# A fused attention and mixture-of-experts kernel on one core: third buffer for first weights, routing of two batches in single steps between expert slots

## Chip, cores, metric

One core of a Trainium2 chip. The metric is the device time of one execution in microseconds.

## What is computed

x is 8 batches of 128 channels on 32 x 32 pixels, so 1024 tokens of 128 numbers each.

```python
x = _L0_conv_ref(x, ...)                      # 8-head softmax attention, heads of 16, + x
t = _to_tokens(x)
t = t + _L1_attn_ref(_ln_t(t), Wq, Wk, Wv)    # 0/1 spikes, causal mask of scores > 0.1, times spikes of v
t = t + _L1_ffn_ref(_ln_t(t), Wr, br, W1, b1, W2, b2)
```

The last line is the part that matters here. Of eight experts each token takes one:

```python
route_prob = softmax(xt @ Wr + br); routes = argmax(route_prob); p_max = max(route_prob)
h = gelu(xt @ w1 + bb1)            # 128 -> 512, of the expert
y = h @ w2 + bb2                   # 512 -> 128
out = y where routes == e, times p_max / p_max
```

## The kernel before

Three stages follow each other in one program. `attention_kernel` computes the first attention. `middle_stage` does the spiking attention, the second normalisation and the routing, batch by batch (B = 8). `expert_stage` and `result_stage` share the rest. There is no scheduler: each engine's order is written out in its function, and semaphores hold the engines together.

**Routing of a batch.** Variances of the tokens (`spread`, `variances` on DVE), an inverse root on POOL (`inverse_root`, L1225), normalised tokens in z_all (`normal2` on DVE, `z2_of` on ACT, four tiles of 128 tokens each), their transposes (`turn2` on PE, emptied by ACT), the logits (`logits` on PE), the exponential on ACT, the choice of an expert (`choose`, eight DVE operations on 64 numbers a partition), sums of choices over tokens on PE (`sums`), each token's place among its expert's tokens (`positions`), and last a scatter of the batch's rows of z_all to that place in the DRAM tensor rows_in (`scatter`, POOL, eight indirect DMAs a batch, L1222). DVE's operations depend on each other, so `step` lets each wait for the one before it; what it is given as `beside` is issued between the two.

**Expert slots.** rows_in is cut into tiles of 128 rows of one expert: SLOTS = 71 tiles at most. A table of tiles (`table` on DVE) gives each slot its row in rows_in (slot_row), its expert (slot_expert) and the place of its weights (slot_start). It is made in two parts: slots 0 to 32 once five batches are placed, slots 33 to 70 (`table(1)`) once all are. A slot s goes through these steps:

- SP loads the tile into x_in (L1802, ring of 16). For that it first loads the row numbers of up to 24 slots into registers (L1795). For slot 33 it waits before that for the tails, the table's row numbers and the scatters of the last batches (L1790 to L1794).
- PE transposes it (`turn`, L1827), DVE copies that to xt (`copy_xt`, L1897, two buffers).
[...]
- PE multiplies up (`up`, L1835, eight matmuls), ACT takes Gelu (L1869), PE multiplies down (`down`, L1844, eight), DVE adds the bias into y (`result`, L1903, ring of 16). The y, ps_x and xt of the trace may be called mask or bank, as they lie in tiles of those names.
- POOL scatters y to the tokens' places in rows_tok (`tell`, L1808), which `result_stage` reads back, adds and transposes to the output, from slot 50 on between the slots.

In PE's slot s stand up(s + 1), turn(s + 2), down(s); in DVE's slot s (L1905) weights_of(s + 2), copy_xt(s + 2), result(s).

**The order around the change.** The attention part needs nothing more of PE once batch 7's counts are done, at about 932. Slots 0 and 1 start there, while the choice of batch 6 and nearly all routing of batch 7 are still to do. They are put between the slots: the constants of L1005 and L1006 say ahead of which slot PE does the sums of batch 6 (3), the late transposes of batch 7 (6), its logits (7) and its sums (11), and from which slot on POOL sends one scatter of batch 6 (4) and of batch 7 (13) ahead of each result. DVE's order is L1729 to L1751: a slot stands after each four operations of a choice, and four slots stand inside `table(1)`. The two late transposes share one PSUM bank (LATE_BANK), so the second waits until ACT has emptied the first (L1283).

## Time and profile before

| | us |
|---|---|
| median of three runs | 1108.11 |
| lowest, highest | 1102.11, 1109.21 |
| profiled execution | 1108.51 |
| its span, first to last instruction | 1106.8 |
| PE, DVE, ACT, POOL busy in it | 1060.0, 871.2, 796.3, 332.9 |

Times in the profile count from the span's start. A row of the timeline is one instruction or a group merged: its start, how long, engine, line, operation, output<-inputs, count, and in brackets the idle time of its engine ahead of it and who ended that. PE's rows are modelled at their ends: eight matmuls that start every 0.11 us and show 1.06 us reach 0.17 us into what follows.

### The profile page before, as it was taken

The numbers are of one execution on the slowest core, as the hardware profiler recorded it, in microseconds if no ns is written. First come the engines' busy times: TensorE is split into PE (matmuls) and PEld (weight loads), VectorE is DVE, ScalarE is ACT, GpSimd is POOL, SyncE is SP. The second block draws the span as 40 slices with busy tenths as digits, with TensorE's granted clock in tenths as the row PEclk, the third lists the DMA queues.
The fourth block names the chain that finished last, engine by engine and source line by source line (L and its number), as shares of the span: only waits on it lengthen the run. The fifth ranks groups of instructions, "written<-read, shape, count | busy, mean of one in ns | idle before, by whom it ended". The sixth has DMA issues, their size and how long they took to land. (4 is left out here: it accounts for less than half of the span.)

```text
span 1106.8 us, 23763 instructions
## 1 busy us (share of the span) xinstructions
PE 1060.0 (96%) x8019; PEld 496.1 (45%) x8027; DVE 871.2 (79%) x1972; ACT 796.3 (72%) x1706; POOL 332.9 (30%) x390
## 2 busy tenths in 40 slices
PE   8899999999999999999999999999898997989996
PEld 4222333333233333333323333332357765889995
DVE  5779978988987998898799789899257886564574
ACT  6558777877887887788787788878756743646564
POOL 2531031114105102310510311002632656675543
PEclk9789999999999999999999999999989997999998
DMA  1625005302500620350160043000070112333354
GB/s 56 135 57 150 7 2 122 90 9 65 146 2 1 167 44 2 98 115 1 33 171 9 1 115 78 2 2 20 2 189 11 35 34 62 73 88 83 110 195 139
DMA packets 57693, 75.30 MB, mean 68 GB/s; under 512 B 15225, under 2 KB 33018, under 8 KB 57578
## 3 DMA queue, kind: packets, MB, share of 16 engines
q1 hardware_dynamic: 53224, 64.91, 23.4%
q0 software_dynamic: 4320, 8.89, 2.4%
q8 instruction: 68, 1.11, 0.4%
q14 instruction: 47, 0.39, 0.1%
q10 hardware_dynamic: 34, 0.01, 0.0%
HBM read 46.85 MB, written 26.65 MB: 66 GB/s over the span
## 5 line engine op out<-in xcount | busy, mean ns | idle before, releaser
L857 DVE TENSOR_REDUCE neg_half<-slot 128x1 f32<-128x512 f32 x992 | 618.2, 683 | 87.4 <-PE slot L559 83.6
L734 ACT ACTIVATE probs<-ring 128x512 f32<-128x512 f32 x1024 | 532.9, 602 | 103.2 <-PE ring L590 102.7
L590 PE MATMUL ring<-stack_q,stack_k 50*128 50x512 bf16 (+1 forms) x2048 | 413.9, 382 | 1.8 <-issue 1.8
L559 PE MATMUL slot<-stack_k,stack_q 48*128 48x512 bf16 x1008 | 351.8, 384 | 4.8 <-DVE neg_half L857 3.4
L626 PE MATMUL acc<-probs,v_sb 128*32 128x512 f32 x2048 | 275.4, 610 | 0.0
L590 PEld LDWEIGHTS ring<-stack_q,stack_k 50*128 50x128 bf16 (+1 forms) x2048 | 131.0, 94 | 237.0 <-issue 174.8
L559 PEld LDWEIGHTS slot<-stack_k,stack_q 48*128 48x128 bf16 x1008 | 94.2, 94 | 138.8 <-DVE neg_half L857 92.2
L1869 ACT ACTIVATE mask<-bank,w_of 128x128 f32<-128x128 f32 x284 | 80.8, 368 | 52.3 <-PE bank L1835 51.7
L471 POOL CAST m_parts<-neg_max 128x16 bf16<-128x16 f32 x32 | 6.3, 196 | 343.3 <-DVE neg_max L863 341.2
L1808 POOL DMA_INDIRECT rows_tok<-mask,x_in x71 | 72.1, 1016 | 59.6 <-DVE mask L1903 54.4
L1835 PE MATMUL bank<-xt,w_of 128*128 128x128 f32 x568 | 78.3, 282 | 5.6 <-DVE w_of L1893 4.5
L1844 PE MATMUL bank<-w_sb,mask 128*128 x568 | 75.5, 276 | 0.7 <-ACT mask L1869 0.4
L1222 POOL DMA_INDIRECT rows_in<-z_all,pos x64 | 63.2, 988 | 37.3 <-PE bank L1320 11.4
L1835 PEld LDWEIGHTS bank<-xt,w_of 128*128 128x128 f32 x568 | 70.7, 196 | 8.3 <-DVE w_of L1893 6.1
L1844 PEld LDWEIGHTS bank<-w_sb,mask 128*128 128x128 f32 x568 | 69.1, 192 | 1.6 <-issue 1.3
L626 PEld LDWEIGHTS acc<-probs,v_sb 128*32 128x32 f32 x2048 | 40.5, 108 | 61.3 <-issue 33.5
L487 POOL CAST parts<-full 128x512 bf16<-128x512 f32 x28 | 17.1, 609 | 135.3 <-ACT full L823 135.3
L524 POOL TENSOR_SCALAR xr<-xr,b_sum 128x1024 f32<-128x1024 f32 x8 | 22.7, 2843 | 103.7 <-DMA xr<-in_x 91.1
L1903 DVE TENSOR_TENSOR mask<-bank,b_sb 128x128 f32<-128x128 f32 x71 | 20.6, 290 | 36.4 <-PE bank L1844 36.4
L1437 ACT ACTIVATE mask<-bank 128x512 bf16<-128x512 f32 (+1 forms) x80 | 35.5, 469 | 16.8 <-PE bank L1332 14.9
L1893 DVE COPY w_of<-w_sb 128x516 f32 x71 | 31.6, 445 | 19.3 <-issue 14.1
L1312 PE MATMUL bank<-zt,w_t 128*128 128x512 f32 x64 | 37.5, 681 | 0.6 <-ACT w_t L1457 0.6
(200 smaller groups left out, 1066.9 us busy)
## 6 DMA issues: line engine op xcount, KB each, us to landing
parts_dram<-parts SPq DMA_DIRECT2D x32, 384.0 KB, 4.7
stack_k<-parts_dram SPq DMA_DIRECT2D x32, 192.0 KB, 3.9
stack_q<-parts_dram SPq DMA_DIRECT2D x64, 96.0 KB, 3.5
x_in<-rows_in SPq DMA_DIRECT2D x71, 64.5 KB, 2.4
xp<-in_x SPq DMA_DIRECT2D x8, 512.0 KB, 4.9
xr<-in_x SPq DMA_DIRECT2D x8, 512.0 KB, 3.8
out<-zt SPq DMA_DIRECT2D x16, 256.0 KB, 3.0
stack_k<-parts_dram SPq DMA_DIRECT2D x30, 128.0 KB, 3.4
```

What stands on the lines that cost most here:

```text
L559: return pe.matmul(out[:, :], queries(u, BB, q % 2, ht)[rows, qt * P:(qt + 1) * P], stack_k[u % STACK_BUFS][rows, BB, ht, half * HALF:(hal ...
L590: return pe.matmul(out[:, :], stack_k[s % STACK_BUFS][rows, run, ht, kt * P:(kt + 1) * P], queries(s, run, half, ht)[rows, :], start=run = ...
L626: mm = pe.matmul(acc[32 * h:32 * h + 32, :], v_sb[s // G % 2][:, kt, s % G * HG + h, :], probs[:, j % PROBS, h, :], start=(kt == 0), stop= ...
L734: act.activation(probs[:, j % PROBS, h, :], ring[n % S_BANKS][:, :], ACT.Exp).then_inc(s_empty[n % S_BANKS], 1)
L857: dve.tensor_reduce(neg_half[q % 2][:, half, k:k + 1], slot[n % M_BANKS][:, :], AX.X, ALU.max, negate=True).then_inc(m_empty[n % M_BANKS], 1)
L1222: pool.indirect_dma_start(rows_in, bass.IndirectOffsetOnAxis(ap=pos[:, t:t + 1], axis=0), z_all[:, t, :], None).then_inc(s_sent[sum(b >= n ...
L1312: pe.matmul(out[:, :], w_t[:, s, :], zt[b % 2][:, half * HALF:(half + 1) * HALF], start=True, stop=True).then_inc(s_fill, 1)
L1437: act.activation(mask[b % 2][:, m, lo:hi], bank_of(job)[:, 0:hi - lo], ACT.Sign).then_inc(s_taken["act"], 1)
L1808: pool.indirect_dma_start(rows_tok, bass.IndirectOffsetOnAxis(ap=x_in[:, s % X_RING, C:C + 1].bitcast(U32), axis=0), y[:, s % Y_RING, :], ...
L1835: mm = pe.matmul(ps_h[s % 2][:, k * P:(k + 1) * P], w1_of[:, s % 2, k * P:(k + 1) * P], xt[:, s % 2, :], start=True, stop=True)
L1844: mm = pe.matmul(ps_y[s % 2][:, 0:C], hid_t[:, s % 2, k * P:(k + 1) * P], w2_flat[:, bass.ds(start + k * C, C)], start=(k == 0), stop=(k = ...
L1869: last = act.activation(hid_t[:, s % 2, k * P:(k + 1) * P], ps_h[s % 2][:, k * P:(k + 1) * P], ACT.Gelu, bias=w1_of[:, s % 2, HID + k:HID ...
```

## The change

Line numbers of the changed kernel are higher by up to 12.

- A third place for first weights, in the part of mask[0] that y and the hidden layer already use (`third`). weights_of runs three slots ahead, and in DVE's slot s the order is copy_xt(s + 2), weights_of(s + 3), result(s).
- Routing of batches 6 and 7 spread out: two operations of a choice between two slots instead of four; the late transposes ahead of slots 9 and 10, one each; logits ahead of 11, the sums ahead of 5 and 17.
- `table(1)` in ten pieces with a slot inside or behind each; its three operations on 38 x 32 numbers are done as two halves of 19 x 32.
- The scatters of a batch all stand in a row, ahead of the result of slot 6 for batch 6, of slot 18 for batch 7. The inverse root of batch 7 stands ahead of the result of slot 4 instead of 1.
- SP loads the row numbers ahead of its wait for the scatters.

```diff
-X_RING, Y_RING = 16, 16
+X_RING, Y_RING, W_RING = 16, 16, 3
...
-SUM_AT, Z2_AT, TURN2_AT, LOGIT_AT, SUM2_AT = 3, 4, 6, 7, 11
-SEND_AT, SEND2_AT = 4, 13
+SUM_AT, ROOT_AT, Z2_AT, TURN2_AT, LOGIT_AT, SUM2_AT = 5, 4, 7, 9, 11, 17
+SEND_AT, SEND2_AT = 6, 18
...
-            if m == 1:
+            if m == ROOT_AT:
                 inverse_root(B - 1)
-            if SEND_AT <= m < SEND_AT + KT:
-                scatter(B - 2, m - SEND_AT)
-            if SEND2_AT <= m < SEND2_AT + KT:
-                scatter(B - 1, m - SEND2_AT)
+            for k in range(KT):
+                if m == SEND_AT:
+                    scatter(B - 2, k)
+                if m == SEND2_AT:
+                    scatter(B - 1, k)
...
-            if m == TURN2_AT:
-                for job in LATE:
-                    turn2(job)
+            if m in (TURN2_AT, TURN2_AT + 1):
+                turn2(LATE[m - TURN2_AT])
...
+            pieces = [(n * slots // 2, (n + 1) * slots // 2) for n in range(2)] if final else [(0, slots)]
+            for n, (lo, hi) in enumerate(pieces):
+                step(dve.tensor_tensor(behind[:, lo:hi, :],
+                                       slot_no[:, first + lo:first + hi].unsqueeze(2).broadcast_to([P, hi - lo, segs]),
+                                       edge_e[:, 1:segs + 1].unsqueeze(1).broadcast_to([P, hi - lo, segs]), ALU.is_ge),
+                     lambda: beside(3 + n))
...
-            if k == KT // 2 - 1:
-                slot(0)
-            if k == KT - 1:
-                slot(1)
+            if k % 2:
+                slot(k // 2)
...
-        choose(B - 1, lambda k: slot(LOGIT_AT + 1 + k // 4) if k in (3, 7) else None)
+        choose(B - 1, lambda k: slot(LOGIT_AT + 1 + k // 2) if k % 2 else None)
...
-        for m in range(SUM2_AT + 5, SLOTS):
+        for m in range(SUM2_AT + 1 + TABLE_PIECES, SLOTS):
...
+    third = free[:, 2 * HID + Y_RING * C:2 * HID + Y_RING * C + HID + HC]
+    w1_at = [w1_of[:, 0, :], w1_of[:, 1, :], third]
...
                 sp.wait_ge(s_table, 2 * phase + 1)
-                sp.wait_ge(s_sent[phase], 16 * KT * sent)
             sp.load(regs[0:n], slot_row[0:1, s0:s0 + n])
...
+            if s0 in FIRST:
+                sp.wait_ge(s_sent[phase], 16 * KT * sent)
...
-            if s >= 2:
-                dve.wait_ge(s_up, s - 1)
-                dve.wait_ge(s_gelu, s - 1)
+            if s >= W_RING:
+                dve.wait_ge(s_up, s - W_RING + 1)
+                dve.wait_ge(s_gelu, s - W_RING + 1)
             expert[s] = expert_of(s)
-            dve.tensor_copy(w1_of[:, s % 2, :], tile_of(w1_sb, expert[s])).then_inc(s_w1, 1)
+            dve.tensor_copy(w1_at[s % W_RING], tile_of(w1_sb, expert[s])).then_inc(s_w1, 1)
...
             if s + 2 < SLOTS:
-                weights_of(s + 2)
                 copy_xt(s + 2)
+            if s + W_RING < SLOTS:
+                weights_of(s + W_RING)
             result(s)
```

How DVE's order stands around one half of the choice of batch 7, before: four operations of the choice, then one slot (number load, weight copy w_of, xt copy, result).

```order
L1588 TENSOR_REDUCE col<-prob 128x8
L1589 RECIPROCAL col<-col 128x8
L1590 TENSOR_TENSOR work<-prob,col 128x64
L1591 TENSOR_REDUCE p_max<-work 128x8
L1883 TENSOR_LOAD slot_expert
L1884 ISA
L1893 COPY w_of<-w_sb 128x516
L1897 COPY xt<-bank 128x128
L1903 ISA
L1903 TENSOR_TENSOR mask<-bank,b_sb 128x128
```

The same place now (a copy into `mask` is one into the third place):

```order
L1590 TENSOR_REDUCE col<-prob 128x8
L1591 RECIPROCAL col<-col 128x8
L1908 COPY xt<-bank 128x128
L1894 TENSOR_LOAD slot_expert
L1895 ISA
L1904 COPY w_of<-w_sb 128x516
L1914 ISA
L1914 TENSOR_TENSOR mask<-bank,b_sb 128x128
L1592 TENSOR_TENSOR work<-prob,col 128x64
L1593 TENSOR_REDUCE p_max<-work 128x8
L1908 COPY xt<-bank 128x128
```

A slot stands after two operations, and the xt copy stands ahead of number load and weight copy.

DVE's order at the end of the table's large operations, before: two of them (1216 numbers a partition in, the reduction to 38) between two results.

```order
L1903 TENSOR_TENSOR mask<-bank,b_sb 128x128
L1668 TENSOR_TENSOR mask<-mask,gap_e 128x1216
L1670 TENSOR_REDUCE slot_f<-mask 128x38
L1883 TENSOR_LOAD slot_expert
L1884 ISA
L1893 COPY w_of<-w_sb 128x516
L1897 COPY xt<-bank 128x128
```

Now each half has a slot of its own:

```order
L1914 TENSOR_TENSOR mask<-bank,b_sb 128x128
L1673 TENSOR_TENSOR mask<-mask,gap_e 128x608
L1908 COPY xt<-bank 128x128
L1894 TENSOR_LOAD slot_expert
L1895 ISA
L1904 COPY w_of<-w_sb 128x516
L1914 ISA
L1914 TENSOR_TENSOR mask<-bank,b_sb 128x128
L1677 TENSOR_REDUCE slot_f<-mask 128x19
L1908 COPY xt<-bank 128x128
```

The six halves stand in six slots; the rows that follow them (slot_row) come behind the result of slot 26 instead of slot 15.

POOL's order from its inverse root of batch 7 on, before: scatters (rows_in) one by one between results (rows_tok).

```order
L1229 TENSOR_TENSOR rstd<-var,power 128x8
L1808 DMA rows_tok<-mask,x_in 10112x128 x3
L1222 DMA rows_in<-z_all,pos 67456x129
L1808 DMA rows_tok<-mask,x_in 10112x128
L1222 DMA rows_in<-z_all,pos 67456x129
```

Now:

```order
L1232 TENSOR_TENSOR rstd<-var,power 128x8
L1819 DMA rows_tok<-mask,x_in 10112x128 x2
L1225 DMA rows_in<-z_all,pos 67456x129 x8
L1819 DMA rows_tok<-mask,x_in 10112x128 x12
L1225 DMA rows_in<-z_all,pos 67456x129 x8
L1819 DMA rows_tok<-mask,x_in 10112x128 x53
```

Eight scatters stand between the results of slots 5 and 6, and eight between those of 17 and 18.

## Rows read from the trace of the kernel before

**Rows 1.** By stretch of the expert stage: busy time of each engine, granted clock.

```profile
936.60:989.00 52.40, 46.14 (x376) 43.38 (x377) 32.59 (x124) 29.16 (x90) 34.77 (x34) 0.95 0.34 79
989.00:1048.00 59.00, 59.00 (x529) 58.89 (x528) 28.83 (x93) 35.30 (x125) 33.61 (x35) 1.00 0.34 86
1048.00:1094.00 46.00, 45.58 (x402) 44.56 (x400) 31.94 (x113) 30.97 (x95) 22.72 (x22) 1.00 0.57 190
```

**Rows 2.** Timeline of PE: ups of slots 2 and 20, then a quiet slot.

```profile
942.53 1.13 PE L1835 MATMUL bank<-xt,w_of 128*128 128x128 f32 x8
...
989.02 1.06 PE L1835 MATMUL bank<-xt,w_of 128*128 128x128 f32 x8
...
1009.12 1.06 PE L1844 MATMUL bank<-w_sb,mask 128*128 x8
...
1010.91 0.27 PE L1827 MATMUL bank<-ident,x_in 128*128 128x128 f32 x1
1011.02 1.06 PE L1844 MATMUL bank<-w_sb,mask 128*128 x8
```

**Rows 3.** Timeline of PE around sums (between the first two) and logits.

```profile
946.06 1.06 PE L1844 MATMUL bank<-w_sb,mask 128*128 x8
...
947.19 1.14 PE L1835 MATMUL bank<-xt,w_of 128*128 128x128 f32 x8
...
957.52 0.43 PE L1367 MATMUL ps_small<-b_r,one_row 1*128 1x64 f32 x2
...
959.69 1.14 PE L1835 MATMUL bank<-xt,w_of 128*128 128x128 f32 x8
```

**Rows 4.** Waits from 942 to 989: us in total, times, longest.

```profile
PE bank L1835 <- DVE w_of L1893: 4.5, 8, 1.4
...
PE bank L1844 <- ACT mask L1869: 0.4, 1, 0.4
```

**Rows 5.** Timeline of DVE inside the table.

```profile
978.87 0.28 DVE L1903 TENSOR_TENSOR mask<-bank,b_sb 128x128 f32<-128x128 f32 x1
979.07 1.42 DVE L1668 TENSOR_TENSOR mask<-mask,gap_e 128x1216 f32<-128x1216 f32 x1
...
981.85 0.42 DVE L1893 COPY w_of<-w_sb 128x516 f32 x1
```

**Rows 6.** Timeline of DVE in a quiet slot.

```profile
1008.44 0.29 DVE L1903 TENSOR_TENSOR mask<-bank,b_sb 128x128 f32<-128x128 f32 x1 [0.67 <-PE bank L1844]
1009.04 0.43 DVE L1893 COPY w_of<-w_sb 128x516 f32 x1 [0.31 <-issue]
1009.39 0.28 DVE L1897 COPY xt<-bank 128x128 f32<-128x128 f32 x1
1010.33 0.29 DVE L1903 TENSOR_TENSOR mask<-bank,b_sb 128x128 f32<-128x128 f32 x1 [0.67 <-PE bank L1844]
```

**Rows 7.** Timeline of DVE: an operation on 512 numbers, and batch 7's normalised rows.

```profile
929.06 0.68 DVE L1547 TENSOR_TENSOR t_all<-t_all,bank 128x512 f32<-128x512 f32 x1
...
949.78 1.11 DVE L1575 TENSOR_SCALAR z_all<-t_all,mv,rstd 128x128 f32<-128x128 f32 x4
```

**Rows 8.** SP: two timeline rows, a wait, a row of the critical chain, the page's DMA row.

```profile
990.50 5.14 SPq L1181 DMA_DIRECT2D rows_in<-tails  x8
1005.53 1.51 SPq L1802 DMA_DIRECT2D x_in<-rows_in  x3
...
SPq L1794 <- DMA rows_in<-z_all,pos: 3.9, 1, 3.9
...
929.74 1.72 SPq L1795
...
x_in<-rows_in SPq DMA_DIRECT2D x71, 64.5 KB, 2.4
```

**Rows 9.** Timeline of POOL inside the table: a scatter, and a result beside L1665.

```profile
975.94 0.96 POOL L1222 DMA_INDIRECT rows_in<-z_all,pos  x1 [0.30 <-issue]
977.21 2.04 POOL L1808 DMA_INDIRECT rows_tok<-mask,x_in  x1 [0.31 <-DVE mask L1903]
```

More of the change, by code:

```diff
@@ L995 @@
 LEVELS = ((PREFIX[0], PREFIX[0] + 1), (PREFIX[0], B + 1))
+TABLE_PIECES = 10
 def done_at(n):
@@ L1488, in scalar @@
                 z2_of(B - 1)
-            if m == TURN2_AT + 1:
-                for job in LATE:
-                    turned(job, zt2, lambda back: act.wait_ge(s_logit, back + 1))
+            if m in (TURN2_AT + 1, TURN2_AT + 2):
+                turned(LATE[m - TURN2_AT - 1], zt2, lambda back: act.wait_ge(s_logit, back + 1))
             if m == LOGIT_AT + 1:
@@ L1653, in table @@
             step(dve.tensor_scalar(counted_e, counted_e, 7, None, ALU.arith_shift_right))
-            step(dve.tensor_copy(upto_e[:, 1:levels + 1, :], counted_e))
-            step(dve.tensor_tensor(len_e[:, 0:segs], flat_e[:, E:E + segs], flat_e[:, 0:segs], ALU.subtract),
-                 lambda: beside(0))
+            step(dve.tensor_copy(upto_e[:, 1:levels + 1, :], counted_e), lambda: beside(0))
+            step(dve.tensor_tensor(len_e[:, 0:segs], flat_e[:, E:E + segs], flat_e[:, 0:segs], ALU.subtract))
             step(dve.tensor_tensor_scan(edge_e[:, 1:segs + 1], ones_e[:, 0:segs], len_e[:, 0:segs], float(first),
-                                        ALU.mult, ALU.add))
+                                        ALU.mult, ALU.add), lambda: beside(1))
             dve.tensor_scalar(part_e[:, segs:segs + 1], edge_e[:, segs:segs + 1], -1.0, None, ALU.mult)
@@ L1662, in table @@
                                           scalar=float(P << CODE_BITS), in1=first_e[:, 0:segs + 1],
-                                          op0=ALU.mult, op1=ALU.add), lambda: beside(1))
+                                          op0=ALU.mult, op1=ALU.add), lambda: beside(2))
             step(dve.tensor_tensor(gap_e[:, 0:segs], code_e[:, 1:segs + 1], code_e[:, 0:segs], ALU.subtract))
-            step(dve.tensor_tensor(behind, slot_no[:, first:last].unsqueeze(2).broadcast_to([P, slots, segs]),
-                                   edge_e[:, 1:segs + 1].unsqueeze(1).broadcast_to([P, slots, segs]), ALU.is_ge),
-                 lambda: beside(2))
-            step(dve.tensor_tensor(behind, behind, gap_e[:, 0:segs].unsqueeze(1).broadcast_to([P, slots, segs]),
-                                   ALU.mult))
-            step(dve.tensor_reduce(number, behind, AX.X, ALU.add), lambda: beside(3))
+            pieces = [(n * slots // 2, (n + 1) * slots // 2) for n in range(2)] if final else [(0, slots)]
[4 more added lines that the diff above has]
+                     lambda: beside(3 + n))
+            for n, (lo, hi) in enumerate(pieces):
+                step(dve.tensor_tensor(behind[:, lo:hi, :], behind[:, lo:hi, :],
+                                       gap_e[:, 0:segs].unsqueeze(1).broadcast_to([P, hi - lo, segs]), ALU.mult),
+                     lambda: beside(5 + n))
+            for n, (lo, hi) in enumerate(pieces):
+                step(dve.tensor_reduce(number[:, lo:hi], behind[:, lo:hi, :], AX.X, ALU.add), lambda: beside(7 + n))
             step(dve.scalar_tensor_tensor(out=code, in0=number, scalar=code_e[:, 0:1], in1=slot_at[:, first:last],
@@ L1674, in table @@
                               ALU.arith_shift_right).then_inc(s_table, 1)
+            beside(9)
             step(dve.tensor_scalar(slot_expert[:, first:last], code, (1 << CODE_BITS) - 1, None, ALU.bitwise_and))
@@ L1732, in vector @@
         copy_xt(1)
+        weights_of(2)
         choose(B - 2, beside_choice)
@@ L1736, in vector @@
         positions(B - 2)
-        slot(SUM_AT)
+        for m in range(SUM_AT, Z2_AT):
+            slot(m)
         normal2(B - 1)
@@ L1834, in up @@
             for k in range(HC):
-                mm = pe.matmul(ps_h[s % 2][:, k * P:(k + 1) * P], w1_of[:, s % 2, k * P:(k + 1) * P],
+                mm = pe.matmul(ps_h[s % 2][:, k * P:(k + 1) * P], w1_at[s % W_RING][:, k * P:(k + 1) * P],
                                xt[:, s % 2, :], start=True, stop=True)
@@ L1869, in gelu @@
                 last = act.activation(hid_t[:, s % 2, k * P:(k + 1) * P], ps_h[s % 2][:, k * P:(k + 1) * P], ACT.Gelu,
-                                      bias=w1_of[:, s % 2, HID + k:HID + k + 1])
+                                      bias=w1_at[s % W_RING][:, HID + k:HID + k + 1])
             last.then_inc(s_gelu, 1)
@@ L1875, in vector @@
     def vector(dve):
-        regs = [dve.alloc_register(f"expert{k}") for k in range(3)]
+        regs = [dve.alloc_register(f"expert{k}") for k in range(W_RING + 1)]
         expert = {}
         def expert_of(s):
-            reg = regs[s % 3]
+            reg = regs[s % (W_RING + 1)]
             if s in FIRST:
```

## Prediction

> **What bounds the kernel now.** I read the page's busy shares first: PE is busy nearly throughout, so only a stretch where PE waits can give time back. The view by stretch [rows 1] shows where: three parts of the expert stage. From 936.6 to 989 PE is busy 46.1 of 52.4 us, from 989 to 1048 it is busy all 59.0 us, and from 1048 to 1094 45.6 of 46.0 us. The change acts on the first part; everything before 936 is the same program.
>
> A slot is one expert tile on PE: eight matmuls up, one transpose for a later slot, eight matmuls down. Undisturbed it takes 1.895 us (downs at 1009.12 and 1011.02), of it 0.11 for the transpose, so 0.9 for each eight [rows 2]. Counting ups, slot 2 starts at 942.53 and slot 20 at 989.02: 46.5 us for 18 slots, against 18 x 1.895 = 34.1. In the same stretch PE also does routing work: the logits, 2.17 us from their start to the next up; eight transposes at 0.11, 0.9; two groups of sums, 0.24 each (a down at 946.06 and the next up 1.13 later instead of 0.9), 0.5 [rows 3]. That is 3.6. **The rest, 46.5 - 34.1 - 3.6 = 8.8 us, is stall.** The chip's clock is no part of it: the granted clock is 1.00 from 989 on and 0.95 in the first part, where slots 0 and 1, ahead of these 46.5, hold the low part.
>
> Who is waited for: PE's ups wait 4.5 us in eight waits for the weight copy on DVE (L1893), and one down 0.4 us for ACT [rows 4]; the second late transpose waits for ACT to empty the one bank. The view counts a wait from the end of the modelled matmul, so its sum is under the 8.8 of the starts. The mechanism is in one stretch of DVE [rows 5]: result at 978.87, then two table operations one after the other, 1.42 us the first, and only at 981.85 the weight copy on which an up waits.
>
> **DVE's cycle.** In a quiet slot [rows 6]: result at 1008.44, weight copy 0.60 later (0.31 of it idle, while the sequencer loads the expert's number), xt copy 0.35 after that; a result could follow the xt copy 0.2 later, as the operation at 979.07 follows a result [rows 5]. So one slot costs DVE 0.60 + 0.35 + 0.21 = 1.16 us, and 1.90 - 1.16 = 0.73 us is free for routing. Before, the piece between two results stands ahead of the copy that the next up needs, while the free time lies behind it, waiting for the down; only some 0.2 us of it is hidden.
>
> **The change part by part.**
>
> *Third buffer, xt copy first.* The same two copies are made, so DVE's cycle stays 1.16 (I take the number's load as unhidden again behind the xt copy, 0.31; before, a routing operation longer than that could cover it). The weight copy is now for a slot one later and drops off the path. What an up now needs in time is the xt copy. It follows a transpose, so the free 0.73 us all lies ahead of it: a piece of up to 0.73 + 0.18 (the xt copy's own slack) = 0.9 us stalls nothing, if lag does not build up. DVE's copy into a third place costs what it cost before, 0.43.
>
> *Single steps.* Choosing now puts two operations of some 0.23 us between results (0.5), with two statistics of 0.28 in the first two slots (about 1.05): I take 0.4 for all of these. Positions take 1.2 us, but PE's sums stand beside their start: 0.1 each, 0.2. The normalised rows take 1.11 [rows 7] and their shift before them, 1.28 together: 0.4 over the 0.9. ACT's own four rows still push one gelu, 0.5.
>
> *Late transposes in two slots.* The second one's wait goes, as the bank is emptied a slot earlier; nothing of it is among the stalls below. The 0.9 us of transposes remain.
>
> *Logits.* PE's 2.17 remain, and so does what follows: ACT loads a table for Exp and one for Gelu around them, and the next down is late. The down's wait for ACT was 0.4 in the view [rows 4]; with a semaphore's way and the xt copy behind it I keep 0.7.
>
> *Table.* Ten pieces instead of four. An operation on 1216 elements took 1.42 [rows 5], one on 512 took 0.68 [rows 7]: 0.74 us for 704 more elements, so 608 elements take 0.68 + 96 x 0.00105 = 0.78. Halves double the fixed part: six of 0.78 are 4.7 us against 3 x 1.42 = 4.3. With 1.16 a piece of 0.78 makes a cycle of 1.95, 0.05 over PE's: 0.3 over six. The first piece (six small operations, 1.17) is 0.3 over, the piece with code and first half 0.1, the last piece (reciprocal and gain behind it, 1.15) 0.3.
>
> Stalls that remain: 0.4 + 0.2 + 0.4 + 0.5 + 0.7 + 0.3 + 0.3 + 0.1 + 0.3 = 3.2. **Gain in these slots 8.8 - 3.2 = 5.6.** Bounds: 8.8, if no slot stalls any more; and 0.5, if only the 4.5 us of waits for L1893 go and some 16 cycles with a piece each pay 0.25 of the load that a piece covered before. I take 5.6, as each stall that remains is priced from its own piece.
>
> *Supply at slot 33.* This is new and costs. SP loads the row numbers of slots 33 to 56 from the finished table, then issues the loads of those rows. Before, the table was long done and SP waited for the scatters: the tails' issues ended at 995.64, the wait of 3.9 us at 999.5, and the first load went out at 1005.53, 6.0 us later [rows 8]. PE wanted it later still: up 20 at 989.02, 12 x 1.895 to up 32 and 0.9 to the transpose make 1012.7, so 4.8 us were to spare behind a landing of 2.4. Now the row numbers come behind the result of slot 26. An up's result follows 1.9 + 1.0 + 1.21 = 4.1 us after it (the next up, its down, and 1.21 from the down at 1009.12 to the result at 1010.33 [rows 2, 6]), so result 26 stood at 989.02 + 11.4 + 4.1 = 1004.5. It moves by 5.6 + 0.3 (the last piece's stall comes behind it) to 998.6; two small operations make 999.3, the 6.0 of number load and first issue 1005.3, the landing 1007.7. The transpose is due at 1012.7 - 5.6 = 1007.1. **Wait 0.7 us** with a semaphore's 0.1, once; the next loads stay ahead. Bounds: the 6.0 could be 2.6, as at the start of the stage (24 numbers in 1.72 us at 929.74 [rows 8] and some 0.9 to the issue), then nothing is lost; a landing one us slower makes it 1.7. I take 6.0: the same instruction in the same company.
> The Trainium skill, page "Runtime: NRT & Kernel Launch", section on instruction fetch mechanics, has a register load at about 200 ns for each register even in bulk. By it 24 numbers take 4.8 us, an estimate, and the wait would be about 0.3 shorter; the load at 929.74, 24 numbers in 1.72 us, does not agree with it.
>
> *Scatters in a row.* Eight of 0.96 + 0.30 = 1.27 us each [rows 9], 10.1 us in which POOL sends no result. Results queue behind: from the eighteenth slot five or six wait, and POOL then gains 0.6 us a slot. y and x_in are rings of 16, so nobody waits. The second row ends near 993, landed by 997, against 1005.3 for the first use: hidden, with some 8 us to spare. The number load moved ahead of the wait for the scatters changes nothing, as that wait is over by then.
> A tensor_tensor on DVE held a POOL issue: 2.04 us instead of 0.96 beside L1665 (977.21). Four halves could add 4.3 us at most to the row of eight, still hidden.
> The Trainium skill, page "SBUF — State Buffer", section "Who interferes with whom", has tensor_tensor not holding descriptor generation up. By that rule the 4.3 would be 0; the 2.04 beside L1665 does not agree.
>
> *Slots 52 to 70.* Adds of 0.6 or 1.1 us stood ahead of the weight copy too; PE idles 0.4 there [rows 1]. I take 0.3, bounds 0 and 0.4. The end behind slot 70 is unchanged.
>
> **Sum.** 5.6 - 0.7 + 0.3 = 5.2 us. The profiled execution took 1108.5 us (span 1106.8 and 1.7 around it), 0.4 from the median of 1108.1, so 1108.5 - 5.2 = **1103.3 us**, 0.5% less. The runs of before span 1102.1 to 1109.2, and about 1% is what a measurement tells from no change.
>
> **The rivals.**
> *A. The numbers load fast.* The load takes 1.7 as at 929.74 and pieces hide fully where I left 0.05 to 0.4. For it: that row. Against: the 6.0 at the same place. Gain 5.6 + 0.3 with the load alone, 8.8 + 0.3 with no stall left: 1102.6 to 1099.4. Chance 0.15.
> *B. DVE's budget binds.* The third buffer moves waits but adds the unhidden 0.31 to each cycle with a piece, and lag runs from slot to slot. For it: the 0.31 idle [rows 6]. Against: DVE was busy 32.6 us in the first part [rows 1]; less 1.0 a slot for the copies and the result that is 14 us of routing, some 17 with the dispatch between its 60 operations, and over 28 slots 0.6 each, under 0.73. Gain 0.5 to 4, with the wait at 33 in it: 2.2 in the middle, 1106.3. Chance 0.22.
> *C. Slower: a hole at slot 33.* The table's rows come ten slots later than before, and x_in 33 to 35 with them. It decides from a first landing 5.2 us later than 1007.7, at one us for each us more: 7 later gives 1110. That needs scatters that land 13 us later than worked out or a number load of 11 us. For it: number load and first issue took 2.6 us once and 6.0 us once. Against: the 8 us to spare. Chance 0.05.
> *D. No effect:* PE's waits in truth belonged to ACT and stay; 1108. Against: rows 4 name the weight copy eight times. Chance 0.05.
> The forecast has 0.53, with 1101.5 to 1105.5 as its own range.
>
> Faster by over 1% needs 11 us, more than the 8.8 of stall: 0.04. Slower by over 1%: C at its worst, 0.03. Within 1%: 0.93. The range leaves out the ends of A and C: 1099 to 1109.
>
> **What would show it.** Right: ups of slots 3 to 30 at 1.90 but for some of up to 2.3 and the logits; waits for L1904 gone; the waits for xt short; SP's first load of the second part near 1006 and one PE wait for DMA x_in of about 1 us. Wrong: PE waits for xt in most slots (B), no wait for x_in (A), a wait over 5 us (C).

## The result and the profile after

| | before | after |
|---|---|---|
| median of 20 runs each, us | 1106.93 | 1101.88 |
| lowest, highest | 1101.35, 1110.86 | 1094.52, 1104.83 |
| profiled execution, its span | 1108.51, 1106.8 | 1100.42, 1098.7 |

The ratio is 0.9945, interval [0.9928, 0.9962]: 0.5% less, 5.1 us between the medians. The forecast was 1103.3 against 1108.5, 5.2 less.

The weight copy is what DVE does in `weights_of`: it loads the expert's number into a register (L1883) and copies that expert's first weights, 128 x 516 numbers, into the place from which the slot's matmuls up read them.

The two profiled spans differ by 8.1 us, and that is more than the change did. The first eight matmuls up of the expert stage start at 936.66 before and at 934.01 after, so 2.65 us came earlier, in a program that is the same up to there. The clock rows differ in it: within the first 110 us PE ran at half of the granted clock (1.2 GHz instead of 2.4) for 20.5 us before and for 17.1 after, and before has another 3.4 us of it from 873.3 on, where the kernel after has none. No run shows that the change, which acts later, did this. In the profiles of the experiments below (but for the one that adds work ahead of it) the first up stands anywhere from 928.1 to 936.8, whatever was changed behind it. So I read the stretch from the first up to the last: **153.70 us before, 148.58 after, 5.1 less.** In parts:

| stretch of ups | before | after | gain |
|---|---|---|---|
| slots 0 to 3 | 8.32 | 9.65 | -1.33 |
| 3 to 32 | 66.93 | 60.47 | 6.46 |
| 32 to 33 | 1.90 | 2.80 | -0.90 |
| 33 to 70 | 76.55 | 75.66 | 0.89 |
| behind the up of 70 | 16.40 | 16.09 | 0.31 |

By stretch (length, then PE, PEld, DVE, ACT, POOL with counts, granted clock, DMA share, GB/s) the kernel after has, against [rows 1]:

```profile
934.00:982.00 48.00, 46.79 (x383) 45.47 (x384) 27.75 (x113) 29.40 (x90) 30.71 (x31) 0.91 0.30 77
982.00:1042.60 60.60, 60.17 (x536) 59.73 (x535) 37.37 (x111) 35.79 (x126) 37.52 (x39) 1.00 0.36 96
1042.60:1086.00 43.40, 43.40 (x387) 42.89 (x385) 32.10 (x110) 30.13 (x92) 22.27 (x21) 1.00 0.57 190
```

PE is idle for 1.2 us of the first part, where it was 6.3, and for 0.4 in the second: the hole at slot 33. In the first part the clock is lower than before, 0.91 against 0.95.

PE's timeline around the two ups that follow each other in the table, slot 20 to the beginning of slot 21, against [rows 2] (start, duration, engine, line, operation, output<-inputs):

```profile
981.23 1.06 PE L1846 MATMUL bank<-xt,mask 128*128 128x128 f32 x8
982.12 0.27 PE L1838 MATMUL bank<-ident,x_in 128*128 128x128 f32 x1
982.23 1.06 PE L1855 MATMUL bank<-w_sb,mask 128*128 x8
983.12 0.61 PE L1846 MATMUL bank<-xt,w_of 128*128 128x128 f32 x4
```

981.23 to 983.12 is 1.89: in the middle of the table a slot now takes what a quiet slot takes.

PE's waits from 943.7 to 982, against [rows 4]:

```profile
engine line waited for: us in total, times, longest us
PE bank L1855 <- ACT mask L1880: 0.7, 2, 0.4
```

The eight waits for the weight copy are gone. What is left is two downs that wait for gelu. DVE in the table's halves, against [rows 5]:

```profile
987.23 0.29 DVE L1914 TENSOR_TENSOR mask<-bank,b_sb 128x128 f32<-128x128 f32 x1
987.44 0.78 DVE L1668 TENSOR_TENSOR mask<-slot_no,edge_e 128x608 f32<-128x608 f32 x1
988.14 0.28 DVE L1908 COPY xt<-bank 128x128 f32<-128x128 f32 x1
988.66 0.62 DVE L1904 COPY w_of<-w_sb 128x516 f32 x1 [0.24 <-issue]
989.21 0.27 DVE L1914 TENSOR_TENSOR mask<-bank,b_sb 128x128 f32<-128x128 f32 x1
989.40 0.78 DVE L1673 TENSOR_TENSOR mask<-mask,gap_e 128x608 f32<-128x608 f32 x1
990.11 0.28 DVE L1908 COPY xt<-bank 128x128 f32<-128x128 f32 x1
990.56 0.43 DVE L1904 COPY mask<-w_sb 128x516 f32 x1 [0.18 <-issue]
991.04 0.29 DVE L1914 TENSOR_TENSOR mask<-bank,b_sb 128x128 f32<-128x128 f32 x1
```

A half shows 0.78 us, as worked out, but the xt copy starts 0.70 behind its start. DVE's cycle with a half in it is 1.83 (989.21 to 991.04), under PE's 1.895, so nothing builds up. The cycle ahead of it took 1.98 (987.23 to 989.21), as its weight copy took 0.62 instead of 0.43; PE's ups stayed 1.90 apart there.

Slot 33. SP's wait and its first issue (two answers), against [rows 8]:

```profile
SPq L1803 <- DVE slot_row L1680: 10.1, 1, 10.1
```
```profile
1003.34 4.91 SPq L1813 DMA_DIRECT2D x_in<-rows_in  x9
```

and DVE and PE around it:

```profile
997.22 0.18 DVE L1680 TENSOR_SCALAR slot_row<-slot_code 128x38 int32<-128x38 int32 x1
```
```profile
1004.13 1.06 PE L1846 MATMUL bank<-xt,mask 128*128 128x128 f32 x8
1005.30 0.33 PE L1838 MATMUL bank<-ident,x_in 128*128 128x128 f32 x1
1005.94 1.15 PE L1855 MATMUL bank<-w_sb,mask 128*128 x8 [0.32 <-issue]
1006.93 1.06 PE L1846 MATMUL bank<-xt,w_of 128*128 128x128 f32 x8
```

slot_row is there at 997.40, the load goes out 5.94 later, and the transpose starts at 1005.30 where 1004.13 + 0.89 = 1005.02 was due. It is 0.28 late, but the down behind it stands 0.64 after it instead of 0.11 [rows 2], and that down takes 0.1 more to the next up. Together 0.9.

### The profile page after: what moved, and what is told of

Its sections match the earlier page's. It is cut to its first block and busy times, and to the rows that moved or that the text cites. A ratio compares the mean times of both kernels' runs of the same rounds, so it can differ in the third digit from the quotient of the medians.

```text
span 1098.7 us, 23765 instructions
## 1 busy us (share of the span) xinstructions
PE 1056.4 (96%) x8019; PEld 495.7 (45%) x8027; DVE 874.9 (80%) x1975; ACT 796.1 (72%) x1706; POOL 331.9 (30%) x390
## 5 line engine op out<-in xcount | busy, mean ns | idle before, releaser
L1880 ACT ACTIVATE mask<-bank,w_of 128x128 f32<-128x128 f32 x192 | 54.6, 369 | 31.5 <-PE bank L1846 31.2
L487 POOL CAST parts<-full 128x512 bf16<-128x512 f32 x28 | 17.1, 610 | 135.2 <-ACT full L823 135.2
L1846 PE MATMUL bank<-xt,w_of 128*128 128x128 f32 x384 | 53.1, 283 | 1.4 <-DVE xt L1908 1.3
L1846 PEld LDWEIGHTS bank<-xt,w_of 128*128 128x128 f32 x384 | 48.3, 198 | 2.2 <-DVE w_of L1904 1.1
L1440 ACT ACTIVATE mask<-bank 128x512 bf16<-128x512 f32 (+1 forms) x80 | 35.6, 470 | 17.1 <-PE bank L1336 15.2
L1908 DVE COPY xt<-bank 128x128 f32<-128x128 f32 x71 | 20.5, 289 | 27.6 <-PE bank L1838 26.6
L679 PE MATMUL ring<-xp,w_qk 128*128 128x512 f32 x64 | 37.9, 676 | 0.4 <-ACT probs L777 0.4
L1880 ACT ACTIVATE mask<-bank,mask 128x128 f32<-128x128 f32 x92 | 26.2, 367 | 15.7 <-PE bank L1846 15.7
```

The source lines that it names most:

```text
L679: pe.matmul(out[:, :], w_qk[s][:, :], xp[b % 2][:, half * HALF:(half + 1) * HALF], start=True, stop=True).then_inc(s_fill[0], 1)
L1440: act.activation(mask[b % 2][:, m, lo:hi], bank_of(job)[:, 0:hi - lo], ACT.Sign).then_inc(s_taken["act"], 1)
L1846: mm = pe.matmul(ps_h[s % 2][:, k * P:(k + 1) * P], w1_at[s % W_RING][:, k * P:(k + 1) * P], xt[:, s % 2, :], start=True, stop=True)
L1880: last = act.activation(hid_t[:, s % 2, k * P:(k + 1) * P], ps_h[s % 2][:, k * P:(k + 1) * P], ACT.Gelu, bias=w1_at[s % W_RING][:, HID + k ...
```

## The experiments

Line numbers are a few higher or lower in each. All are measured in the same way: ups start to start, one profile for each kernel. Where a stretch was changed by nothing in the edit it repeats well: 3 to 32 is 60.47 in the kernel after, 60.43 in e4 and in e5. "Timed" is the ratio to before, with its interval; kernels that ran once have none.

| kernel | 0-3 | 3-12 | 12-16 | 16-32 | 32-33 | 34-70 | 0-70 | timed |
|---|---|---|---|---|---|---|---|---|
| before | 8.32 | 24.00 | 10.07 | 32.86 | 1.90 | 74.66 | 153.70 | 1 |
| after | 9.65 | 21.33 | 8.33 | 30.81 | 2.80 | 73.76 | 148.58 | 0.9945 [0.9928, 0.9962] |
| e1_buffer | 9.39 | 23.24 | 8.45 | 32.33 | 1.90 | 73.52 | 150.73 | 0.9934 [0.9904, 0.9964] |
| e2_spread | 6.96 | 22.11 | 9.60* | 33.31 | 2.35 | 74.07 | 150.30 | 0.9965 [0.9938, 0.9992] |
| e3_weights_first | 9.56 | 22.12 | 9.83* | 33.19 | 2.29 | 74.69 | 153.58 | 0.9952 [0.9929, 0.9974] |
| e4_few_numbers | 9.64 | 21.28 | 8.33 | 30.82 | 1.90 | 73.83 | 147.69 | 0.9928 [0.9901, 0.9956] |
| e5_fill | 6.69 | 21.28 | 8.33 | 30.81 | 1.90 | 74.60 | 145.50 | 0.9935 [0.9910, 0.9959] |
| e6_scatters_apart | 8.03 | 21.30 | 9.29* | 30.81 | 2.88 | 73.57 | 147.78 | |
| e7_whole_table | 9.56 | 21.29 | 8.32 | 31.82 | 1.90 | 73.62 | 148.41 | |
| e8_choice_in_fours | 9.59 | 21.30 | 8.33 | 30.82 | 3.00 | 73.95 | 148.88 | |
| e9_turns_together | 8.04 | 22.26 | 8.33 | 30.80 | 2.95 | 73.74 | 148.02 | |
| e10_xt_first_two | 8.36 | 23.13 | 9.49 | 38.62 | 2.35 | 84.98 | 169.25 | |

\* A half-clock stretch of 3.4 us fell into these slots. They are compared only where that is said. The timed intervals are some 0.3% to each side, 3 us, wider than most of the terms; they order the versions only roughly. By the timed runs alone e1_buffer, which spreads nothing, is as fast as the full change (0.9934 against 0.9945). That the spreading adds something is shown by the profiles alone. 0-70 contains slots 0 to 3 and the starred ones, where the clock differs, so it is compared only with that said.

**e1_buffer: before, with the third buffer and the xt copy first, nothing spread.**

```diff
-X_RING, Y_RING = 16, 16
+X_RING, Y_RING, W_RING = 16, 16, 3
...
+        weights_of(2)
...
             if s + 2 < SLOTS:
-                weights_of(s + 2)
                 copy_xt(s + 2)
+            if s + W_RING < SLOTS:
+                weights_of(s + W_RING)
             result(s)
```

> The kernel before with only the third place for first weights and the order xt copy, weight copy, result; nothing is spread. Measure: from the first up (slot 0) to the last (slot 70), 153.7 us before, 148.6 after, and slots 3 to 33. Theory (the xt copy first lets DVE's free 0.73 us of a slot cover a piece up to 0.9): pieces of four operations stall 0.1 instead of 0.5, but the table's pieces of 1.7, 2.9 and 1.9 us and the two late transposes of one bank still stall, so only 1.5 to 2 us of the 5 are gained: 151.7 to 152.2. Rival 1 (the buffer does all): 149. Rival 2 (only the spreading does it): 153.7.

From first to last up it took 150.73, less than the 151.7 to 152.2 expected, although slots 0 to 3 took 1.07 more than before. From 3 to 33 it gains 2.91, over half of the 5.56 that the full change gains there, and not the expected 1.5 to 2. Of it 1.62 lie in slots 12 to 16, with the positions of batch 7, the small operations of the table and its first large one. Up 17, behind the other two large ones, follows up 16 by 3.52 as before.

**e2_spread: after, with two buffers and the old order of the copies.**

```diff
-X_RING, Y_RING, W_RING = 16, 16, 3
+X_RING, Y_RING, W_RING = 16, 16, 2
...
-        weights_of(2)
...
+                weights_of(s + 2)
                 copy_xt(s + 2)
-            if s + W_RING < SLOTS:
-                weights_of(s + W_RING)
             result(s)
```

> The changed kernel with two weight buffers and the old order weight copy, xt copy, result; all spreading kept. Theory: a piece still stands ahead of the copies that the next up needs, and before some 0.6 us of a piece were hidden (the number's load included), so single steps are hidden but the statistics, positions, normalised rows and halves of 0.78 stall 0.15 to 0.6 each: 151 us from first to last up. Rival 2 (spreading alone): 149. Rival 1: near 153.7.

From first to last up it took 150.30; 151 were expected. A slot number means different routing in the two orders: before and in e1 the positions of batch 7 and the table stand between ups 12 and 18, in the spread kernels between ups 18 and 30. So the two orders are compared from 3 to 32 as a whole. There the buffer and its order alone gain 66.93 - 64.02 = 2.91, the spreading alone 66.93 - 65.01 = 1.92 with 3.4 us of half clock in it, and both 6.46. A stretch as long cost e6 0.96 (9.29 against 8.33 from 12 to 16), so an estimate for the spreading alone is 2.9: nearly half each, and both together some 0.6 more than the sum. Within the spread order, where the slots hold the same work, the buffer and its order give 22.11 - 21.33 = 0.78 from 3 to 12 and 33.31 - 30.81 = 2.50 from 16 to 32. With the buffer alone two operations of 1.42 in a row do not fit into the time that is free; with the spreading alone each of ten pieces stands ahead of the copies on which the next up waits. From 62 to 70, where nothing is spread, the kernels with the buffer and the xt copy first take 17.35 us and before and e2 take 17.62 and 17.60.

**e3_weights_first: after, three buffers, but the weight copy ahead of the xt copy.** This asks whether the buffer or the order does it.

```diff
         def slot(s):
+            if s + W_RING < SLOTS:
+                weights_of(s + W_RING)
             if s + 2 < SLOTS:
                 copy_xt(s + 2)
-            if s + W_RING < SLOTS:
-                weights_of(s + W_RING)
             result(s)
```

> The changed kernel, three places for first weights, but in DVE's slot the weight copy stands ahead of the xt copy again. Theory (it is the place of the xt copy that counts): about as with two buffers, 151 us. Rival (it is the buffer, whose copy is then ready a slot early): 148.6 as in the changed kernel.

3 to 12 took 22.12 and 16 to 32 took 33.19: those of e2_spread with two buffers, 22.11 and 33.31. In these two stretches the third buffer by itself does nothing. From first to last up it took 153.58, where 151 were expected: slots 0 to 3 took 2.60 more than in e2, with 10.2 us of half clock there instead of none, and 34 to 70 took 0.62 more. For the up at 982.60 DVE and PE show why:

```profile
980.71 0.29 DVE L1914 TENSOR_TENSOR mask<-bank,b_sb 128x128 f32<-128x128 f32 x1 [0.41 <-PE bank L1855]
...
981.80 0.50 DVE L1904 COPY mask<-w_sb 128x516 f32 x1 [0.41 <-PE bank L1846]
982.23 0.28 DVE L1908 COPY xt<-bank 128x128 f32<-128x128 f32 x1
```
```profile
981.47 1.06 PE L1855 MATMUL bank<-w_sb,mask 128*128 x8
982.60 1.13 PE L1846 MATMUL bank<-xt,w_of 128*128 128x128 f32 x8
```

The up was due at 982.37. The xt copy ends at 982.51, behind a weight copy that nobody wants yet, and the up starts at 982.60. (The view of waits names the weight copy for this one; DVE's rows show that the xt copy ended last.)

**e10_xt_first_two: after, two buffers, xt copy first.** The fourth corner.

```diff
-X_RING, Y_RING, W_RING = 16, 16, 3
+X_RING, Y_RING, W_RING = 16, 16, 2
...
-        weights_of(2)
```

> The changed kernel with two weight buffers but the xt copy ahead of the weight copy: the fourth corner beside e2 (two, weights first), e3 (three, weights first) and the change (three, xt first). Theory (the order gives the gain, the third place only makes it possible): the xt copy stands 1.27 after an up, the weight copy 0.60 behind it and an up 0.55 behind that, 2.42 instead of 1.895: 0.5 us lost in nearly every slot, some 35 us in all, about 183 from first to last up. Rival (the order costs nothing by itself, so the buffer was not needed): 148.6.

A slot without other work took 2.33 us instead of 1.90, where 2.42 were expected, so the loss is 0.43 a slot. From first to last up it took 169.25, and the one run 1118.06. About 183 were expected; slots that carry other work of PE lost less, so 20.7 us were lost in all and not some 35. DVE and PE in a quiet slot of it:

```profile
1019.96 0.29 DVE L1913 TENSOR_TENSOR mask<-bank,b_sb 128x128 f32<-128x128 f32 x1
1021.18 0.29 DVE L1907 COPY xt<-bank 128x128 f32<-128x128 f32 x1 [0.93 <-PE bank L1837]
1021.71 0.43 DVE L1903 COPY w_of<-w_sb 128x516 f32 x1 [0.24 <-issue]
1022.19 0.29 DVE L1913 TENSOR_TENSOR mask<-bank,b_sb 128x128 f32<-128x128 f32 x1
```
```profile
1020.98 1.06 PE L1854 MATMUL bank<-w_sb,mask 128*128 x8
1022.19 1.16 PE L1845 MATMUL bank<-xt,w_of 128*128 128x128 f32 x8 [0.16 <-DVE w_of L1903]
1023.19 0.27 PE L1837 MATMUL bank<-ident,x_in 128*128 128x128 f32 x1
```

The xt copy waits for the transpose, so with two buffers the weight copy of the next slot stands behind that wait and ends at 1022.14, 0.27 after the up was due at 1021.87. The up starts 0.32 late, and the transpose behind it stands 1.00 after it instead of the 0.9 of a quiet slot: together 0.42. The order needs the third buffer; the buffer alone gives nothing from 3 to 12 and 16 to 32 (e3). The gain is one change of two parts.

**e7_whole_table: after, the three large operations whole (three pieces instead of six).**

```diff
-TABLE_PIECES = 10
+TABLE_PIECES = 7
...
-            pieces = [(n * slots // 2, (n + 1) * slots // 2) for n in range(2)] if final else [(0, slots)]
+            pieces = [(0, slots)]
```

> The changed kernel with the table's three large operations whole (seven pieces instead of ten). Theory: DVE's cycle is 1.16 + 1.43 = 2.6, so each of the three slots stalls 0.5 to 0.7, +1.8 us over slots 3 to 33; the numbers are ready three slots (5.7 us) earlier, so the 0.9 at slot 33 goes: 64.1 instead of 63.3. Rival (halves hide nothing, as the work is the same): 62.4, the 0.9 gone and nothing lost.

16 to 32 took 31.82, 1.0 more than with halves, less than the 1.8 that I had put on it. In PE's order three ups are late: 2.47, 2.07 and 2.13 after the one before. The first is 0.57 late, about what 1.42 exceeds the free 0.9 by; then the cycle of DVE with such a piece, 2.07, sets PE's:

```profile
989.79 0.28 DVE L1908 COPY xt<-bank 128x128 f32<-128x128 f32 x1
...
990.53 1.41 DVE L1673 TENSOR_TENSOR mask<-mask,gap_e 128x1216 f32<-128x1216 f32 x1
991.86 0.28 DVE L1908 COPY xt<-bank 128x128 f32<-128x128 f32 x1
```

But the row numbers are ready earlier with respect to PE, and slot 33 waits for nothing: 1.90. From 3 to 33 it took 63.33, where 64.1 were expected, against 63.27 in the kernel after; from first to last up 148.41 against 148.58. **By itself the halving is worth nothing here**: it gives 1.0 in the slots and moves 0.9 of it to slot 33.

**e4_few_numbers: after, the first group of numbers behind slot 33 has 4 slots instead of 24.**

```diff
-    GROUP = 24
+    GROUP, FEW = 24, 4
...
-        return [(s, min(GROUP, last - s)) for first, last in zip(FIRST, BOUNDS) for s in range(first, last, GROUP)]
+        at = [s for first, last in zip(FIRST, BOUNDS) for s in range(first, last, GROUP)]
+        at = sorted(at[:at.index(FIRST[-1])] + [FIRST[-1]] + list(range(FIRST[-1] + FEW, SLOTS, GROUP)))
+        return [(s, e - s) for s, e in zip(at, at[1:] + [SLOTS])]
```

> The changed kernel, but SP's first group of row numbers of the table's second part holds 4 numbers instead of 24 (then 24 and 10). Theory (the 5 us of the number load make the wait at slot 33): the load takes under 1.5 us, x_in 33 is issued some 4 us earlier, the wait at its transpose goes and slot 33's 0.9 us with it: 147.7 us from first to last up. Rival (the wait is the row of scatters, or the DMA): the issue moves, the 0.9 stays.

slot_row is ready at 999.08 in it and the first load goes out at 1000.42, 1.34 later instead of 5.94:

```profile
998.89 0.19 DVE L1680 TENSOR_SCALAR slot_row<-slot_code 128x38 int32<-128x38 int32 x1
```
```profile
1000.42 11.69 SPq L1815 DMA_DIRECT2D x_in<-rows_in  x9
```

Up 33 follows up 32 by 1.90, and the stretch from first to last up is 147.69, 0.9 less than after. 20 numbers fewer saved 4.60, 0.23 us each. Most of the time behind slot_row is the load of numbers (SP's load takes 5.00 in the kernel after and 0.87 here), and with it gone the halves' gain stays. Its stretch is the shorter one in the profiles; timed it is 0.9928, which the runs cannot tell from 0.9945.

**e8_choice_in_fours: after, a slot after each four operations of a choice, as before.**

```diff
-            if k % 2:
-                slot(k // 2)
+            if k % 4 == 3:
+                slot(k // 4)
...
+        slot(2)
+        slot(3)
...
-        choose(B - 1, lambda k: slot(LOGIT_AT + 1 + k // 2) if k % 2 else None)
+        choose(B - 1, lambda k: slot(LOGIT_AT + 1 + k // 4) if k % 4 == 3 else None)
+        slot(LOGIT_AT + 3)
+        slot(LOGIT_AT + 4)
```

> The changed kernel with the choices of batches 6 and 7 in fours again, a slot after each four operations. Theory (a piece up to 0.9 us is hidden behind the xt copy's transpose): four operations of batch 7 take 1.0, 0.1 over; those of batch 6 with four statistics take 2.1 once, 1.2 over: at most +0.6 from slot 3 to 33 and up to +0.5 before. Rival (every piece must be a single step or two): +0.3 to 0.5 for each of the four pieces, 1.5 in all.

3 to 12, 12 to 16 and 16 to 32 are those of the kernel after within 0.03, so the expected loss of up to 0.6 did not come. Up 33 follows by 3.00 instead of 2.80; it is 2.88 in e6 and 2.95 in e9, so 0.2 there is no larger than what kernels differ by. With the xt copy first, four operations of some 0.23 fit whole into the free time of a slot. Cutting the choice finer than that brings nothing.

**e9_turns_together: after, both late transposes ahead of one slot, as before.**

```diff
-            if m in (TURN2_AT, TURN2_AT + 1):
-                turn2(LATE[m - TURN2_AT])
+            if m == TURN2_AT:
+                for job in LATE:
+                    turn2(job)
...
-            if m in (TURN2_AT + 1, TURN2_AT + 2):
-                turned(LATE[m - TURN2_AT - 1], zt2, lambda back: act.wait_ge(s_logit, back + 1))
+            if m == TURN2_AT + 1:
+                for job in LATE:
+                    turned(job, zt2, lambda back: act.wait_ge(s_logit, back + 1))
```

> The changed kernel with both late transposes ahead of slot 9, as before ahead of slot 6. Theory: the second waits for ACT to empty the one bank, 0.8 in the waits view and 1.0 us by the starts: 64.3 from slot 3 to 33 instead of 63.3. Rival (the wait was hidden under ACT's own lateness there): 63.3.

3 to 12 took 22.26, 0.93 more, and 3 to 33 64.34, as expected: PE waits for the one bank, as its timeline has it:

```profile
953.29 0.60 PE L1309 MATMUL bank<-ident,z_all 128*128 128x128 f32 x4
954.67 0.63 PE L1309 MATMUL bank<-ident,z_all 128*128 128x128 f32 x4 [0.78 <-ACT zt L1431]
```

**e6_scatters_apart: after, one scatter ahead of each of eight results.**

```diff
-            for k in range(KT):
-                if m == SEND_AT:
-                    scatter(B - 2, k)
-                if m == SEND2_AT:
-                    scatter(B - 1, k)
+            if SEND_AT <= m < SEND_AT + KT:
+                scatter(B - 2, m - SEND_AT)
+            if SEND2_AT <= m < SEND2_AT + KT:
+                scatter(B - 1, m - SEND2_AT)
```

> The changed kernel with one scatter ahead of each of eight results (from slots 6 and 18 on) instead of eight in a row. Measure as before: first to last up, 148.6 us in the changed kernel, slots 3 to 33 63.3. Theory (the row is hidden behind table and number load either way): within 0.3 of both. Rival (the row paces the ups or the loads for slot 33): over 1 us less or more.

3 to 12 and 16 to 32 are 21.30 and 30.81, up 33 follows by 2.88: no effect. Scatters in a row cost nothing and bring nothing.

**e5_fill: e4_few_numbers with 14 matmuls more around the first transposes.** This asks whether the 1.33 us lost in slots 0 to 3 are the clock's. The products are of spikes that lie in SBUF, and the slot's own result overwrites them.

```diff
+FILL_A, FILL_B = 8, 3
...
+        def fill(count):
+            for _ in range(count):
+                pe.matmul(ps_y[0][:, :], fill_w, fill_x, start=True, stop=True)
+
         def begin():
+            fill(FILL_A)
             pe.wait_ge(s_ew, 16 * (E + 3))
             turn(0)
+            fill(FILL_B)
             up(0)
             turn(1)
+            fill(FILL_B)
```

> The kernel e4 (4 numbers in the first group) with 8 + 3 + 3 matmuls of 512 columns on PE that compute nothing used, ahead of the first transpose, behind it and behind the second. Slots 0 to 3 took 7.0 us in the one trace where the granted clock was 1.00 there, 8.0 to 8.3 where the low level lasted 6.8 us, 9.4 to 9.7 where it lasted 10.2. Theory (dense work ahead keeps the clock up): no low stretch from slot 0 on, up 0 to up 3 in 7.5 (with 0.6 of fill), 1.3 us gained net of 1.8 us of fill ahead. Rival (the low stretch comes whatever PE does there): 10.5 and some 3 us lost in all.

The half-clock stretch at the beginning of the stage is 6.8 us long before, 10.2 after, 6.8 in e6, e9 and e10, 10.2 in e1, e3, e4, e7 and e8, and e2 has none. 0 to 3 follows it: 6.96 with none, 8.03 to 8.36 with 6.8 us, 9.39 to 9.65 with 10.2. At 6.8 us the changed kernels e6 and e9 take 8.03 and 8.04, less than the 8.32 of before. In these stretches (the same columns as above) before has

```profile
934.70:941.50 6.80, 4.93 (x22) 4.11 (x21) 2.62 (x14) 2.70 (x7) 3.73 (x4) 0.50 0.63 146
```

after has

```profile
932.80:943.00 10.20, 8.87 (x40) 8.11 (x40) 4.20 (x18) 4.26 (x12) 4.65 (x5) 0.50 0.46 102
```

and e5_fill, with PE kept busy,

```profile
934.80:938.20 3.40, 3.20 (x9) 1.30 (x11) 0.79 (x4) 0.26 (x1) 2.76 (x3) 0.50 0.70 142
938.20:945.70 7.50, 6.65 (x51) 5.45 (x50) 3.64 (x16) 4.25 (x13) 1.91 (x2) 1.00 0.31 71
```

The filled kernel has the low clock for one stretch of 3.4 us, and its slots 0 to 3 take 6.69 instead of e4's 9.64. But its first up stands 3.27 later, 939.02 against 935.75, while the low stretch from 921 to 931 is only 0.3 later. So 2.95 is given back and 3.0 paid, and the timed ratio is no better, 0.9935. This is one profile, and e2 has no low stretch there without any filler, so it is not shown that the filler shortened it. A shorter filler was not tried.

## Why the prediction held, and where it did not

*What bounds the kernel* held. PE's stalls in 3 to 32 were 66.93 - 29 x 1.895 - 3.6 = 8.4 us, and 1.9 are left. The waits for L1893 were the mechanism, and e3 and e10 add what the prediction only argued: that the xt copy has to be first, and that it needs the third place, as this order costs 0.43 a slot without it. Rival D is out.

*The stalls that remain* were put at 3.2 and are 1.9, so this term of the sum was mis-sized by 1.3, nearly all in two lines of it. (The 8.8 that it was taken from counts from slot 2; slot 3 had 0.55 of stall, which is most of why the gain from 3 to 32 exceeds the 5.6 by 0.9 and not by 1.3.)

| | predicted | measured, by late ups |
|---|---|---|
| choice | 0.4 | 0.1 (13, just ahead of the choice) |
| positions | 0.2 | 0.2 (7, 19) |
| normalised rows | 0.4 | 0.2 (9) |
| ACT's rows and a gelu | 0.5 | 0.6 (10) |
| logits and tables of ACT | 0.7 | 0.8 (12, 14) |
| table, first to last piece | 1.0 | 0.1 (30, 31) |

The table and the choice had been priced from a cycle of 1.16 + 0.78 = 1.95 with the number's load as unhidden; the cycle of 1.83 above shows a half taking 0.70 and the result 0.5 behind the weight copy's start. e7 tells the same from the other side: I had 1.8 for whole operations, and it was 1.0. That pieces hide fully was one half of rival A, and for DVE's table and choice it came out nearly so; what remains is mostly ACT's. The down behind the logits, with the 0.7 that was given to it:

```profile
966.97 1.06 PE L1846 MATMUL bank<-xt,w_of 128*128 128x128 f32 x8
967.87 0.27 PE L1838 MATMUL bank<-ident,x_in 128*128 128x128 f32 x1
968.54 1.15 PE L1855 MATMUL bank<-w_sb,mask 128*128 x8 [0.40 <-ACT mask L1880]
```

The down was due at 967.87 + 0.11 = 967.98 and came 0.56 late; with the 0.1 to the next up that is 0.66.

*The parts, each by itself,* had no values in the prediction. They are 0.93 for the late transposes apart (e9), less than 0.1 for the halves with what they cost at slot 33 (e7: 63.33 against 63.27 from 3 to 33), and nothing for the single steps of the choice (e8) and the scatters in a row (e6). The moved places of sums, logits and inverse root had no experiment of their own. Nor had SP's number load ahead of its wait for the scatters; the view of SP's waits has no wait for them in the kernel after, as the prediction said.

*Supply at slot 33.* Predicted 0.7, measured 0.9. The 6.0 for number load and first issue was 5.9; the landing to the transpose 1.96 instead of 2.4. The transpose is only 0.28 late. What I had left out is that the down behind it, ready otherwise, is late too, by half a microsecond more. The place, the mechanism and the sign held; rival A's fast load is out (5.94 at the same place), and so is C: the hole cost 0.9 and the kernel did not get slower. The prediction looked for a wait of PE of about 1 us for x_in. The view has it on the weight load, with 0.3 us:

```profile
PEld bank L1838 <- DMA x_in<-rows_in: 0.3, 1, 0.3
```

The Trainium skill, page "Runtime: NRT & Kernel Launch", section on instruction fetch mechanics, has about 200 ns for each register in a load. The page has this for loads from HBM; slot_row lies in SBUF. The 0.23 us for each number that e4 saved agrees with the figure; the 24 numbers in 1.72 us at the beginning of the stage [rows 8] do not. What makes the two differ stays open.

*Scatters.* The second row of eight ended at 991.8, predicted near 993. Beside halves two of the eight took longer than 0.96:

```profile
987.79 1.26 POOL L1225 DMA_INDIRECT rows_in<-z_all,pos  x1 [0.31 <-issue]
989.36 0.96 POOL L1225 DMA_INDIRECT rows_in<-z_all,pos  x1 [0.30 <-issue]
990.62 1.20 POOL L1225 DMA_INDIRECT rows_in<-z_all,pos  x1 [0.30 <-issue]
```

0.5 us together instead of the bound of 4.3, and 1.47 and 1.76 beside the whole operations of e7. The Trainium skill, page "SBUF — State Buffer", section "Who interferes with whom", has tensor_tensor not holding descriptor generation up, with a reason that it marks as inferred. Here two of the scatters took 0.30 and 0.24 more beside one.

*Slots 52 to 70 and the end.* Predicted 0.3, bounds 0 and 0.4; measured 0.76 (and 0.13 from 33 to 52, 0.31 at the end). From 62 to 70 the stretch is 17.62 before, 17.60 in e2, 17.68 in e3, and 17.35 in after, e1, e4 and e5 alike: 0.27 is the new order's. From 52 to 62 it is 22.78 before, 22.29 after, but 22.04 to 23.12 in kernels that are alike there, for slots 53 and 61 vary. Without these two, 52 to 62 is 17.35 in all eight kernels that have the third buffer and the xt copy first, 17.95 before, 17.92 in e3 and 17.42 in e2. Slot 54 makes 0.07 of that in each; the rest is slot 60, which took 2.43 before and 2.39 in e3, but 1.90 in e2. So 0.34 is shown for the new order, the 0.27 with these 0.07, and slot 60's 0.5 is open, as one of three kernels without the order does not have it.

*Slots 0 to 3* had no term of their own, and lost 1.33: the prediction put the clock at nothing. The loss follows the length of the half-clock stretch there, which is 6.8 us in e6 and e9 and 10.2 in the kernel after, though all three do the same up to it; no run shows that the change set it. Slot 3's 0.55 of stall did go: up 3 follows up 2 by 1.90 in e5, e6 and e9 and by 2.45 before; in the kernel after the low clock hides it. With the 1.33 the terms are 6.46 - 0.90 + 0.89 + 0.31 - 1.33 = 5.4, against the forecast's 5.2. The slots gave 0.9 more than predicted, the tail 0.6 and the end 0.3; the clock took 1.3 and slot 33 another 0.2. So the total is this close by luck: errors of 1.8 us on one side and 1.5 on the other cancel. Rival B, DVE's budget, is out: the view has no wait of PE for xt from 943.7 to 982.

## What to carry to other kernels

When an engine copies two things for the next step, put first the one whose source is ready last, and give the other one more buffer; here the buffer alone was worth nothing and the order alone lost 0.43 us a slot. Look for the free time of a busy engine and ask on which side of the awaited copy it lies: pieces that fit ahead of that copy cost nothing, and cutting them finer than that is work for nothing. A table that is ready later by design needs its first consumer shortened too: load the few numbers that are due, not the whole group.

## What had not been expected of the hardware

- A transpose that waited 0.3 us for a DMA cost 0.9: the down behind it stood 0.64 after it instead of 0.11, with 0.32 of it an idle time that no semaphore explains. It goes away with the wait (e4).
- 24 numbers loaded by SP took 5.94 us to the first issue, 4 took 1.34, in the same place; the earlier group of 24 took 1.72 by itself at the beginning of the stage.
- The half-clock stretch at the beginning of the expert stage lasted 0, 3.4, 6.8 or 10.2 us, and slots 0 to 3 took 6.7 to 9.65 with it. That difference is as large as most terms of the sum, and it differs between profiles of kernels that do the same up to it. What sets it is open.
